# Embedding pipeline of a fused image-and-atom transformer layer: row path one slot later, first maxima inside the last slots

### Which function is being tuned?

```
h = concat(image_rows(x), text_rows(x_txt))      # image rows: layernorm, W_lin, layernorm, + pos
def image_rows(x): 
    x = layernorm(patches(x)) * g1 + b1          # (32, 36, 768)
    x = layernorm(x @ W_lin + b_lin) * g2 + b2   # (32, 36, 192)
    return concat(cls, x) + pos
def text_rows(ids):                              # a function of the atom id alone
    c = atom_configs[ids]
    return (c != 0) @ sub_e + max(c - 1, 0) @ occ_e
q, k, _ = split(layernorm(h) @ w_qkv)            # the keys serve as values too
h = h + softmax(q k^T * 192 ** -0.5) k @ w_out
l = layernorm(h); e = argmax(softmax(l @ Ws + bs))
h = h + (gelu(l @ W1[e] + b1[e]) @ W2[e] + b2[e]) * max_prob
```

### What was edited?

The path of a row tile moves one slot later: slot `j` transposes, rounds and projects tile `j - 2` where it was `j - 1`, and its product for values moves out of the projection into the slot behind, `j - 3`. The loop over slots is two longer. The normalization of rows (`tile_normal`) goes from GpSimd to VectorE; squares, deviations, keys and queries are put in another order in their engines' programs. Three small transfers (`g1`, `b1v`, `bl_all`) go to SyncE's queue, right behind `W_lin`; the second half of the images is fetched behind `w_out`, and the mask is stored later. The zeroing of `V`, `hrow` and `vt` goes from GpSimd to ScalarE, most of it in slots 5 to 8. The sums over equal atoms (`same`) and the small products around them go from the first slots to slots 2 to 10, and the constants `neg_id`, `sel`, `tri` to slot 1. The maxima of images 0 and 1 are computed in slots 13 to 15 of this loop, in banks 3 and 5, and left out of attention's steps; bank 3 and 5 serve no other maxima. A buffer (`same`) is placed elsewhere, over memory of the images.

```diff
-SMALLS = (1, 2, 3, 4, 5)
+SMALLS = (2, 3, 4, 8, 9)
+EARLY = 2
...
+        EARLY_TURNS = {(NWIN + 1, 0): ((0, 0),), (NWIN + 1, 1): ((0, 1),), (NWIN + 2, 0): ((0, 2),),
+                       (NWIN + 2, 1): ((0, 3),), (NWIN + 3, 1): tuple((1, n) for n in range(HJ))}
...
+            sp.dma_start(g1[:], ln1_g.rearrange("(f p c) -> p f c", f=2, c=C)).then_inc(patch_w_in, 16)
+            sp.dma_start(b1v[:], ln1_b.rearrange("(f p c) -> p f c", f=2, c=C)).then_inc(patch_w_in, 16)
+            sp.dma_start(bl_all[:], spread(b_lin.rearrange("(a d) -> a d", a=1), 0, P)).then_inc(patch_w_in, 16)
...
             sp.dma_start(b2r[:], b2).then_inc(b2_in, 16)
-            images_in(1)
             sp.wait_ge(pool_zeroed, 1)
             for j in range(HJ):
                 sp.dma_start(wo[32 * j:32 * j + DH, :, EN:DE],
                              w_out.rearrange("(g j r) d -> j r g d", g=HG, j=HJ)[j]).then_inc(wo_in, 16)
+            images_in(1)
...
-            sp.wait_ge(counted, 1)
-            sp.wait_ge(small_read, 5)
-            sp.dma_start(maskd.rearrange("i a b n -> i (a b n)"), mask[:]).then_inc(mask_out, 16)
...
+            sp.wait_ge(counted, 1)
+            sp.wait_ge(small_read, 7)
+            sp.dma_start(maskd.rearrange("i a b n -> i (a b n)"), mask[:]).then_inc(mask_out, 16)
...
-            for j in range(NWIN + 3):
-                if j < NWIN:
-                    patch_deviation(j)
+            patch_deviation(0)
+            for j in range(NWIN + 4):
                 if 0 <= j - 1 < NT0:
                     deviations(j - 1)
-                    tile_normal(j - 1)
+                if 0 <= j - 3 < NT0:
+                    tile_keys(j - 3)
+                if j + 1 < NWIN:
+                    patch_deviation(j + 1)
                 if j == 0:
+                    pool.wait_ge(place_in, 16 * 3)
+                    pool.tensor_tensor(posr[:], posr[:], spread(b2_all[0:PR, :].unsqueeze(1), 1, G), ALU.add)\
+                        .then_inc(pos_ready, 1)
+                if 0 <= j - 1 < NWIN:
+                    place(j - 1)
+                if 0 <= j - 1 < NT0:
+                    tile_scale(j - 1)
+                if 0 <= j - 3 < NT0:
+                    tile_queries(j - 3)
+                if j == 1:
                     pool.wait_ge(w_ready, 2)
                     wv = wqk_hi[:].rearrange("p k q (h t d) -> p k q h t d", h=H, t=2)[:, :, 1, :, 0, :]
                     pool.tensor_copy(wvl_hi[:, :, 0:D].rearrange("p k (h d) -> p k h d", d=DH), wv)
                     pool.wait_ge(w_ready, 3)
                     wv = wqk_lo[:].rearrange("p k q (h t d) -> p k q h t d", h=H, t=2)[:, :, 1, :, 0, :]
                     pool.tensor_copy(wvl_lo[:, :, 0:D].rearrange("p k (h d) -> p k h d", d=DH), wv).then_inc(w_ready, 1)
-                    pool.wait_ge(place_in, 16 * 3)
-                    pool.tensor_tensor(posr[:], posr[:], spread(b2_all[0:PR, :].unsqueeze(1), 1, G), ALU.add)\
-                        .then_inc(pos_ready, 1)
-                if 0 <= j - 2 < NT0:
-                    tile_scale(j - 2)
-                if 0 <= j - 1 < NWIN:
-                    place(j - 1)
-                if 0 <= j - 2 < NT0:
-                    tile_second(j - 2)
...
+            act.wait_ge(con_in, 16)
+            for i in range(G):
+                last = act.activation(vt[i][:, 0:H * 32], con[0:PR, 0:H * 32], ACT.Copy, scale=0.0)
+            last.then_inc(values_zeroed, 1)
...
             for j in range(NWIN + 4):
+                if j < NWIN:
+                    patch_turned(j)
+                if j in (3, 4):
+                    act.wait_ge(small, j + 1)
+                    act.activation(wstage1[0:DK, (j - 3) * HG * P:(j - 2) * HG * P], bank[3][0:DK, 0:HG * P], ACT.Copy)\
+                        .then_inc(small_read, 1)
+                if 0 <= j - 2 < NT0:
+                    tile_round(j - 2)
+                if j + 1 < NWIN:
+                    patch_window(j + 1)
                 if 0 <= j - 1 < NWIN:
                     y_squares(j - 1)
-                if j < NWIN:
-                    patch_turned(j)
-                if 4 <= j < 6:
-                    act.wait_ge(small, j + 2)
-                    act.activation(wstage1[0:DK, (j - 4) * HG * P:(j - 3) * HG * P], bank[3][0:DK, 0:HG * P], ACT.Copy)\
-                        .then_inc(small_read, 1)
-                if 0 <= j - 1 < NT0:
-                    tile_round(j - 1)
-                if j + 1 < NWIN:
-                    patch_window(j + 1)
-                if 0 <= j - 2 < NT0:
-                    tile_values(j - 2)
+                if 0 <= j - 3 < NT0:
+                    tile_values(j - 3)
                 if j == 1:
+                    act.wait_ge(wo_in, 16 * HJ)
+                    act.activation(wo[:], wo[:], ACT.Copy, scale=W_SCALE).then_inc(late_ready, 1)
                     act.wait_ge(b2_in, 16)
                     act.activation(b2s[:], b2r[:], ACT.Copy, scale=W_SCALE).then_inc(b2_round, 1)
                     act.wait_ge(b2_round, 1)
                     act.activation(b2h[:], b2s[:], ACT.Copy).then_inc(b2_round, 1)
-                if j == 2:
-                    act.wait_ge(wo_in, 16 * HJ)
-                    act.activation(wo[:], wo[:], ACT.Copy, scale=W_SCALE).then_inc(late_ready, 1)
-                if 0 <= j - 1 < NT0:
-                    tile_firsts(j - 1)
+                if 5 <= j < 5 + XS:
+                    act.activation(V[j - 5][:].rearrange("p t h d -> p (t h d)"), con[:, 0:1].broadcast_to([P, 2 * H * 32]), ACT.Copy, scale=0.0).then_inc(values_zeroed, 1)
+                    act.activation(hrow[j - 5][:].rearrange("p t n -> p (t n)"), con[:, 0:1].broadcast_to([P, 2 * (E + ROW)]),
+                                   ACT.Copy, scale=0.0)
+                if 0 <= j - 2 < NT0:
+                    tile_firsts(j - 2)
...
+            def tile_normal(t):
+
+                n = tile_rows(t)
+                if t >= 2:
+                    dve.wait_ge(tile_T, t - 1)
+                dve.wait_ge(dev_rstd, t + 1)
+                dve.tensor_scalar(xnp[t % 2][0:n, :], tile_x(t), mvp[0:n, t, 0:1], rstdp[0:n, t, 0:1], ALU.subtract,
+                                  ALU.mult).then_inc(tile_norm, 1)
...
+            def take_max_img(f, u):
+
+                if u == 0:
+                    max_rows.wait(dve, f.plus(-2))
+                max_img.wait(dve, f, u + 1)
+                dve.tensor_reduce(mxb[f.slot(2)][:, :, 64 + 32 * (1 - u) + DH],
+                                  bank[5 if f.c < EARLY else 0][:, 0:HG * SK].rearrange("p (g n) -> p g n", g=HG),
+                                  AX.X, ALU.max).then_inc(img_taken.sem, 1)
+
+            def take_max_text(f, turn):
+
+                j = (turn + 2) % HJ
+                max_text.wait(dve, f, turn + 1)
+                dve.tensor_reduce(mxa[f.slot(2)][0:NAT, :, 32 * j + DH],
+                                  bank[3 if f.c < EARLY else 7][0:NAT, 0:HG * SK].rearrange("p (g n) -> p g n", g=HG),
+                                  AX.X, ALU.max).then_inc(text_taken.sem, 1)
+
+            def early_maxima(m, turn):
+
+                if turn < IT:
+                    take_max_img(Turn(m), turn)
+                take_max_text(Turn(m), turn)
...
-            for j in range(NWIN + 2):
-                if j < 2:
-                    same_atoms(dve, 2 + j)
-                if j == 2:
-                    dve.wait_ge(small, 4)
+            for j in range(NWIN + 4):
+                if j == 9:
+                    dve.wait_ge(small, 7)
                     dve.tensor_copy(b1T[:], bank[3][:, 0:E * FC])
                     dve.tensor_copy(seen[:, :, 0], bank[3][0:NAT, 64:64 + B]).then_inc(small_read, 1)
-                    dve.wait_ge(small_read, 4)
+                    dve.wait_ge(small_read, 6)
                     dve.tensor_scalar(seen[:, :, 1], seen[:, :, 0], 0.0, ABSENT, ALU.is_equal, ALU.mult).then_inc(counted, 1)
-                if j == 3:
-                    dve.wait_ge(small, 5)
+                if j == 10:
+                    dve.wait_ge(small, 8)
                     dve.tensor_scalar(mask[:], bank[3][0:B, 0:NAT], 0.0, -MASK, ALU.is_equal, ALU.mult)\
                         .then_inc(small_read, 1)
+                if j == NWIN:
+                    dve.wait_ge(act_patchT, NWIN)
+                    dve.memset(bank[5][:], 0.0).then_inc(max_bank_ready, 1)
+                if 0 <= j - 2 < NT0:
+                    tile_rest(j - 2)
                 if j + 1 < NWIN:
                     stats_of_patches(j + 1)
                 if 0 <= j - 1 < NWIN:
                     y_scale(j - 1)
                 if 0 <= j - 1 < NT0:
-                    tile_rest(j - 1)
+                    tile_normal(j - 1)
                 if j < NWIN:
                     y_out(j)
+                for m, turn in EARLY_TURNS.get((j, 0), ()):
+                    early_maxima(m, turn)
+                if 0 <= j - 2 < NT0:
+                    tile_first_keys(j - 2)
```

(199 more changed lines are left out.)

25 lines of the change are left out of this document (3 added, 22 removed).

### What does the profiler show before the change?

One profiled execution on the slowest core, in us unless ns is written; L12 is line 12 of the kernel. 1 busy time (PEld: TensorE's weight loads), 2 busy tenths in 40 slices (PEclk: granted clock), 3 DMA queues, 4 the chain that ended last, 5 costly groups with the idle time before them and its releaser, 6 DMA issues.

```text
span 673.3 us, 26527 instructions
## 1 busy us (share of the span) xinstructions
PE 535.3 (80%) x9552; PEld 469.6 (70%) x9553; DVE 463.6 (69%) x1388; ACT 409.6 (61%) x1076; POOL 354.3 (53%) x521
## 2 busy tenths in 40 slices
PE   2547667866689998789898999884099999999994
PEld 1446666755467777667776777663089999999994
DVE  5754444224458998878897999865567778777783
ACT  1214433221358888778887898882067677777772
POOL 6066854553015888877876888787212222222222
PEclk9968887675569999999998999996589999999998
DMA  8502302102132344433433444410312222222220
GB/s 222 116 1 47 54 28 42 35 14 67 36 63 56 90 88 87 89 84 87 88 88 83 87 89 89 84 44 18 93 42 62 70 63 59 62 69 69 57 55 6
DMA packets 96410, 45.17 MB, mean 67 GB/s; under 512 B 70013, under 2 KB 90791, under 8 KB 96315
## 3 DMA queue, kind: packets, MB, share of 16 engines
q1 hardware_dynamic: 86756, 34.92, 24.0%
q0 software_dynamic: 8032, 8.38, 4.1%
q10 hardware_dynamic: 1526, 0.58, 0.4%
HBM read 28.02 MB, written 12.66 MB: 60 GB/s over the span
## 4 chain that ended last, share of the span: by engine, by line
PE 54%; POOL 14%; issue 10%; DVE 8%; ACT 6%; DMA 5%; ACTq 1%; SPq 0%; POOLq 0%; DVEq 0%
PE bank L1825 8%; PE bank L1618 5%; PE bank L1711 5%; PE bank L1520 5%; PE bank L1552 4%; PE bank L1698 3%; PE bank L1701 3%; ACT pa L1014 2%; PE bank L1803 2%; DMA bl_all<-in_L_tok_b_lin 2%; POOL otl L872 2%; PE bank L1808 2%; PE bank L1807 2%; PE bank L1805 2%; PE bank L1804 2%
## 5 line engine op out<-in xcount | busy, mean ns | idle before, releaser
L883 POOL DMA_INDIRECT out<-res,r x49 | 48.4, 988 | 141.4 <-DVE res L1464 138.0
L1014 ACT ACTIVATE pa<-bank,seen_now 119x468 f32<-119x468 f32 x128 | 83.2, 650 | 44.3 <-PE bank L1618 43.2
L1087 ACT ACTIVATE hf<-bank,b1T 128x128 f32<-128x128 f32 x294 | 81.4, 376 | 34.3 <-PE bank L1808 34.3
L1289 DVE TENSOR_REDUCE mxa<-bank 119x3 bf16<-119x468 f32 x128 | 81.4, 636 | 17.3 <-PE bank L1631 17.1
L1618 PE MATMUL bank<-moving,tabst 32*55 32x156 f16 (+1 forms) x768 | 71.1, 238 | 20.4 <-ACT pa L1014 10.3
L1618 PEld LDWEIGHTS bank<-moving,tabst 32*55 32x55 f16 (+1 forms) x768 | 43.7, 105 | 41.8 <-issue 30.2
L1825 PE MATMUL bank<-w_hi,hh 128*128 x294 | 72.4, 246 | 0.2 <-DVE hl L1457 0.2
L1825 PE MATMUL bank<-w_lo,hh 128*128 x294 | 72.3, 246 | 0.0
L1825 PE MATMUL bank<-w_hi,hl 128*128 x294 | 72.3, 246 | 0.0
L1618 PE MATMUL bank<-q,tabmv 32*64 32x156 f16 (+1 forms) x768 | 69.8, 234 | 2.1 <-issue 2.1
L1457 DVE TENSOR_TENSOR hl<-hf,hh 128x384 f16<-128x384 f32 x98 | 54.5, 559 | 23.7 <-ACT hh L1092 21.9
(11 more groups left out here) (275 smaller groups left out, 2116.1 us busy)
## 6 DMA issues: line engine op xcount, KB each, us to landing
wstage<-in_L_ffn_W SPq DMA_DIRECT2D x32, 192.0 KB
r<-routed SPq DMA_DIRECT2D x49, 96.5 KB, 2.0
wstage<-in_L_ffn_W SPq DMA_DIRECT2D x16, 288.0 KB, 4.2
xi<-in_x SPq DMA_DIRECT2D x6, 576.0 KB, 12.8
moving<-ptm SPq DMA_DIRECT2D x32, 83.2 KB
vimg<-vt SPq DMA_DIRECT2D x12, 219.4 KB, 2.6
tok<-txtd SPq DMA_DIRECT2D x32, 59.5 KB
v<-vimg SPq DMA_DIRECT2D x64, 27.8 KB
```

Of the source, the lines that this page charges most:

```text
L1014: act.activation(pa[a.slot(2)][j][:], bank[4][0:NAT, 0:HG * SK], ACT.Exp, scale=float(D) ** -0.5 / QK_SCALE ** 2, bias=gone).then_inc(exp_ ...
L1087: last = act.activation(hf[s][:, fc, :], bank[2 + 2 * s + c][:, m * P:(m + 1) * P], ACT.Gelu, bias=b1T[:, bass.ds(ex * FC + fc, 1)], scale ...
L1289: dve.tensor_reduce(mxa[f.slot(2)][0:NAT, :, 32 * j + DH], bank[7][0:NAT, 0:HG * SK].rearrange("p (g n) -> p g n", g=HG), AX.X, ALU.max).t ...
```

### How long did it take before?

| what | value |
|---|---|
| median of 3 runs | 671.09 us (670.09 to 671.5) |
| the profiled execution's own time | 675.25 us |
| its span in the profile | 673.3 us |
| TensorE busy | 535.3 us, 80% |
| VectorE, ScalarE, GpSimd busy | 463.6, 409.6, 354.3 us |
| TensorE busy from 100 to 160 us | 45.0 of 60 us, granted clock 0.59 to 0.69 |
| TensorE busy from 160 to 180 us | 9.9 of 20 us, granted clock 0.50 |
| TensorE busy from 220 to 400 us | 161.2 of 180 us, granted clock 0.98 |

### Did it help?

Faster: a run takes 8.3% less time than it did.

The changed kernel takes 615.44 us (612.51 to 619.34, median of four) against 671.3 us (670.09 to 672.57) for the kernel before: ratio 0.917, 95% interval 0.910 to 0.924, 55.9 us less. The two profiled executions, 610.9 and 673.3 us long in span, lie 62.4 us apart. On the two chips of the experiments the kernel before scattered more, 660.2 to 679.2 us over two sets of seven executions, the three shortest (up to 663.7) at a mean granted clock of 0.90 to 0.91 and the others at 0.88 to 0.90, so terms are read from traces, that of the kernel before being of a longer execution (675.25 us, clock 0.889), and medians serve as a check.

What follows compares the result with a forecast made beforehand. The prediction took one chain per slot, with TensorE waiting for normalized rows, to bound the kernel where the change acts. Its terms, 21 + 12 + 13 - 14 = 32 us off, gave about 640 us, range 630 to 655.

Steps and rivals of the forecast that it cites:

- Taking out the wait: Late slots: TensorE's 2.98 us wait before transposing the next tile goes; 11 slots give back about 21 us.
- TensorE's own work, 7.2 us of the 10.2 at the same clock: Late slots: what is left without the wait; with half a microsecond for ScalarE's copies, 7.7 us a slot.
- The start: Ahead of slot 1: with the late bias vector and other work reordered, slot 1 begins near 31, 12 us sooner.
- The end: After the late slots: 13 us gained from early maxima, 14 lost to the deeper pipeline and late expert weights.
- 13 us: First two images' maxima, alone on VectorE from 162.06 to 174.6, move into TensorE's thin last slots: 13 us saved.
- Minus 14: Cost at the end: some 10 us of projections and values from the deeper pipeline, 4 us for expert weights.
- The 4 us for late weights: Attention's start: its first expert weights still wait for the last window's store, put at 4 us.
- The way to the slower side: Slots stay long as the wait moves to VectorE's queue, early maxima save nothing: about 690 us, chance 0.04 slower.
- The rest: The kernel from 176 us on: untouched, should keep its length.

### Why was the prediction right or wrong?

The direction was right, with high confidence, but the size was not: 640 us was forecast, with a range of 630 to 655, and 615.4 was measured. Of 55.9 us gained, 31 were foreseen.

**The main cause.** In each late slot, a turn of the embedding's loop, TensorE waited 2.5 us for rows to be squared, scaled and normalized, and it ran much of its own work at its clock's lower level: the mean granted clock was 0.68 from 100 to 150 us, and an embedding took 3.84 us where it takes 1.95 to 2.19 at 1.00. With the row path a slot behind, and its normalization on VectorE, that wait went and the clock rose with it. The eleven slots between the outputs of windows 0 and 11 shrank from 108.3 to 68.7 us in the traces. The kernel before, given this and little else of the change, brought them to 73.8 us and ran in 642.5 us.

**Taking out the wait: right, and near in size, in part by luck.** 21 us were forecast over eleven slots, at an unchanged clock. With the wait kept and the clock raised, by twelve needless products in every wait, the slots took 93.0 us; with the row path moved as well as the normalization they took 73.8. The difference, 19.2 us, is about what it is worth at a raised clock, 0.89 in the mean of both; no run took out the wait and kept the clock down. The forecast had read the wait half a microsecond too long: 2.98 us belong to the last transpose with a wait, and the slots before it had 2.5. By its own sum 2.5 us would have given 16. And in the kernel of 73.8 us TensorE still waited 1.40 us in a late slot, before its projection.

**The step that failed: "TensorE's own work, 7.2 us of the 10.2 at the same clock".** The same clock was the mistake. The trace before had it at 0.68 from 100 to 150 us, with an embedding of 3.84 us there. It takes 2.19 in the changed kernel, a projection 1.53 instead of 2.36, and the last patch slots 5.04 us instead of the 7.7 forecast. The needless products alone, with every step of the chain kept, brought late slots from 10.2 to 7.34 us at a clock of 1.00, 15.3 us over the eleven, and the kernel from a median of 673.7 us to 657.3. The eleven slots thus gave 39.6 us where 21 were counted. The 15.3 us hold for the traced execution of the kernel before, one of 675 us; its shortest executions on that chip, at 661.7 us, are only 4 us above the kernel with the needless products. How much of the clock's term they already had is open. The Trainium skill (TensorE: Matmul & The Clock Gate, Part 1) says that the chip sets this clock by how busy TensorE has recently been; by that rule these traces agree, 0.68 from 100 to 150 us with 36.8 us of work before, 0.94 from 60 to 90 us with 28.4 of 30 after. Busy time alone does not put all stretches in order: the changed kernel's last slots had 0.50 with 14.5 of 20 us busy.

**The start: right in kind, its size by the mark.** The forecast let a late bias vector and other work ahead of slot 1 go, for 12 us, and the first window's output came 13.0 us sooner (22.3 against 35.3). But the forecast's mark was slot 1, and the second window's output came 18.0 us sooner (29.03 against 46.98). With the row path and its normalization alone moved it came at 41.70, 5.3 us sooner, as slot 1 no longer held a tile behind a wait of 12.58 us. With the three small transfers put back on their old queue the first window's output came at 31.0 and the kernel took 622.6 us, so 8.7 of the 13.0 us are those transfers. The other 4.3 were not taken apart.

**The end: two terms mis-sized, in opposite ways.** "13 us" for the maxima of two images was too much: with them put back into attention's first steps, the changed kernel took 619.6 us, 4 us more with overlapping ranges, and in the traces its first exponential came 2.5 us later. With them in the last slots TensorE runs at a clock of 0.50 there and a projection takes 2.99 us; without them it is at 1.00 up to 104 us and the last projection takes 1.72. "Minus 14" for the deeper pipeline and for late weights was wrong as well: with two slots more and nothing else changed at the end, the way from the last window's output to the first exponential was 31.5 us, and 32.5 before. One projection more stood there, four from the last window's output on instead of three, but three of the four took 1.7 us, where the last two of the kernel before took 3.1: 8.2 us in sum against 8.5. The 4 us for late weights were not taken apart. In sum the end gave 7.6 us, where minus 1 was forecast.

**The way to the slower side did not come.** It had the wait merely move into VectorE's program, with slots as long as before and about 690 us. Slots did not stay long there; VectorE is busy for 51.9 of 68.7 us. The nearest thing to it came with the normalization back on GpSimd: 627.3 us, slots of 7.26 us, with a chain that runs for a part through GpSimd's own operations.

**The rest: right.** Nothing was forecast behind the first exponential, and from the first exponential to the end 497.2 us became 495.0.

### What carries over to other kernels?

Where TensorE waits in every turn and its granted clock stands below 1, a term for the wait alone came out too small here: cost its own work at the upper clock too, and give that case a branch of its own, as here 7.7 us for a slot became 5.0. Read the wait in several turns, as the last one need not be like the others. Needless products in the wait are a cheap way to learn in advance how much of a loop is clock; compare them with several executions of the kernel. Work moved into a slot's free time must be costed at the clock that it leaves behind, and an operation moved off the critical engine must go to one that has room.

### What did the runs show of the hardware?

- The clock was at 0.68 from 100 to 150 us with waits of 2.5 us between 7.7 us of work. It was at 1.00 from 90 to 128 us with the same work and the waits partly filled, a rest of 1.23 us remaining before a tile's transpose.
- The clock can differ between slots with the same waits. With the normalization alone on VectorE and waits of 2.0 us, it was at 1.00 from 94 to 104 us, with slots of 6.84 us, and at 0.69 from 114 to 124 us, with one of 9.26 us.
- Busy time alone does not tell the clock: 14.5 of 20 us were busy in the changed kernel from 100 to 120 us, at 0.50, much of it products of 32 rows; without the early maxima, 8.9 of 13 us were busy from 91 to 104 us, at 1.00. What in the work made the difference was not tried.
- A small transfer landed sooner when it was moved to the queue that carries the large ones, ahead of the images. `bl_all`, issued at 4.22 us on ScalarE's queue, took 15.5 us; issued at 3.16 on SyncE's, right behind `W_lin` and ahead of the images, 6.2 us. The Trainium skill (DMA: Bandwidth & Descriptors, Issuing engines are not separate DMA queues) says that both queues run on the same 16 DMA engines and interleave; the trace agrees that an own queue brought no priority. On ScalarE's queue it was issued behind the images (2.64 us), on SyncE's ahead of them (4.14); queue and order were not told apart.
